# The last stage of a routed feed-forward kernel: sums of expert results by a ratio, half of them on TensorE

### What does this kernel compute?

```python
gate_topk = gate_topk / jnp.maximum(gate_topk.sum(axis=-1, keepdims=True), 1e-12)
h = jax.nn.relu(jnp.einsum('btd,edh->beth', x, W1) + b1[None, :, None, :])
expert_out = jnp.einsum('beth,ehd->betd', h, W2) + b2[None, :, None, :]
out = jnp.einsum('bte,betd->btd', gate_topk, expert_out)   # g0*y0 + g1*y1 per row
...
def _layernorm(x, axis=-1, eps=1e-05):
    m = jnp.mean(x, axis=axis, keepdims=True)
    v = jnp.var(x, axis=axis, keepdims=True)
    return (x - m) / jnp.sqrt(v + eps)
...
x = x + _layernorm(_L0_ffn_ref(_layernorm(x, axis=-1), ...), axis=-1)
```

### Which lines change?

With g0, g1 the gates of a row, the sum is formed as y0 + (g1/g0)*y1, without the weighing, and eps is replaced by eps/g0^2, so that LayerNorm gives the same. Ratio and scaled eps are computed in three more small steps with the gates. Of a unit's four rows per partition, VectorE forms rows 2 and 3 in place in SBUF; rows 0 and 1 are formed by TensorE in PSUM, as identity times y0 plus diag(ratio) times y1, in f32. The sixteen diagonal matrices are made by VectorE behind the last tile.

```diff
@@ -123,6 +123,7 @@
         minus = con[:, 3 * P + 1:3 * P + 2]
         posn = con[:, 3 * P + 2:3 * P + 3]
         gates = sb(top, "gates", [P, TOPK, NT])
+        eps_of, ratio = gates[:, 0, :], gates[:, 1, :]
         mark = sb(top, "mark", [P, TILES])
         past = sb(top, "past", [P, BLOCKS * TILES])
         tile_rows = past.rearrange("p (j b) -> p j b", b=BLOCKS)[:, :, 0]
@@ -301,11 +302,13 @@
         s_yst = [sem(f"tile_out_scattered{n}") for n in range(4)]
 
         M = 4
-        moe_banks = [psT, psA, psB, psC]
-        moe_of = lambda k, m: moe_banks[k % 4][m // 2][:, (m % 2) * D:(m % 2 + 1) * D]
+        sum_banks = [psT, psA, psB, psC]
+        sum_of = lambda q, m: (sum_banks[q % 4][m][:, 0:D] if m < 2
+                               else yp[:, 0, ds((q * M + m) * D, D)])
+        s_dg, s_ps = sem("ratio_diagonals"), sem("pairs_summed")
         s_yp = [sem(f"results_loaded{n}") for n in range(8)]
-        (s_o1, s_o2, s_st4, s_mv4, s_ve4, s_rs4, s_neg4, s_nm4, s_nrm, s_fin) = (sem(n) for n in (
-            "first_weighed", "results_added", "ln4_stats", "ln4_moments", "ln4_var_eps",
+        (s_o2, s_st4, s_mv4, s_ve4, s_rs4, s_neg4, s_nm4, s_nrm, s_fin) = (sem(n) for n in (
+            "results_added", "ln4_stats", "ln4_moments", "ln4_var_eps",
             "ln4_rstd", "ln4_neg_mean", "ln4_shift", "ln4_normed", "final_ready"))
         s_out = [sem(f"out_stored{n}") for n in range(4)]
 
@@ -338,6 +341,7 @@
         yp = sb(top, "yp", [P, TOPK, NT * D])
         nrm = sb(top, "nrm", [P, 2, M * D])
         fin = sb(top, "fin", [P, 4, M * D])
+        diag = sb(top, "diag", [P, NT // 2, P])
         st4 = sb(top, "st4", [P, 2, M, 6])
         mv4 = sb(top, "mv4", [P, 2, M, 2])
         ve4, neg4, rs4, nm4 = (sb(top, n, [P, 2, M]) for n in ("ve4", "neg4", "rs4", "nm4"))
@@ -473,22 +477,12 @@
                 act.wait_ge(s_nm4, q + 1)
                 need(act, s_fin, q - 1)
                 for m in range(M):
-                    mv = nc.scalar.activation(nrm[:, k % 2, m * D:(m + 1) * D], moe_of(k, m),
+                    mv = nc.scalar.activation(nrm[:, k % 2, m * D:(m + 1) * D], sum_of(q, m),
                                               ACT.Identity, bias=nm4[:, k % 2, m:m + 1],
                                               scale=rs4[:, k % 2, m:m + 1])
                 mv.then_inc(s_nrm, 1)
 
-            def weigh(q, k):
-                act.wait_ge(s_yp[k], 32)
-                need(act, s_nrm, q - 3)
-                if q == 0:
-                    act.wait_ge(s_ys, TILES)
-                for m in range(M):
-                    t = q * M + m
-                    nc.scalar.activation(moe_of(k, m), yp[:, 0, ds(t * D, D)],
-                                         ACT.Identity, scale=gates[:, 0, ds(t, 1)]).then_inc(s_o1, 1)
-
-            run_steps(act, NT // M, [(0, weigh), (2, norm4)], 8)
+            run_steps(act, NT // M, [(0, norm4)], 8)
 
         by_pool = lambda q: q % 3 != 2 and q < NT // M - 1
 
@@ -564,18 +558,26 @@
                       4, 4)
 
 
+            for n in range(NT // 2):
+                t = n // 2 * M + n % 2
+                nc.vector.tensor_scalar(diag[:, n, :], ident, ratio[:, t:t + 1], None,
+                                        ALU.mult).then_inc(s_dg, 1)
+
             def combine(q, k):
                 b = k % 2
-                for m in range(M):
-                    v.wait_ge(s_o1, q * M + m // 2 * 2 + 2)
-                    nc.vector.scalar_tensor_tensor(
-                        moe_of(k, m), yp[:, 1, ds((q * M + m) * D, D)],
-                        gates[:, 1, ds(q * M + m, 1)], moe_of(k, m),
-                        ALU.mult, ALU.add).then_inc(s_o2, 1)
-                for m in range(M):
-                    apart(v, (s_mv4, q * M - M),
-                          (s_o2, q * M + m + 1))
-                    nc.vector.bn_stats(st4[:, b, m, :], moe_of(k, m)).then_inc(s_st4, 1)
+                v.wait_ge(s_yp[k], 32)
+                for m in range(2, M):
+                    t = q * M + m
+                    nc.vector.scalar_tensor_tensor(sum_of(q, m), yp[:, 1, ds(t * D, D)],
+                                                   ratio[:, ds(t, 1)], sum_of(q, m),
+                                                   ALU.mult, ALU.add).then_inc(s_o2, 1)
+                need(v, s_mv4, q * M - M)
+                for m in (2, 3, 0, 1):
+                    if m < 2:
+                        v.wait_ge(s_ps, 2 * q + m + 1)
+                    else:
+                        v.wait_ge(s_o2, 2 * q + m - 1)
+                    nc.vector.bn_stats(st4[:, b, m, :], sum_of(q, m)).then_inc(s_st4, 1)
                 apart(v, (s_nm4, q - 1),
                       (s_st4, q * M + M))
                 for m in range(M):
@@ -604,7 +606,7 @@
                 k = k % 2
                 pool.wait_ge(s_mv4, M * q + M)
                 need(pool, s_nm4, q - 1)
-                nc.gpsimd.tensor_tensor(ve4[:, k], mv4[:, k, :, 1], pair(epss), ALU.add) \
+                nc.gpsimd.tensor_tensor(ve4[:, k], mv4[:, k, :, 1], eps_of[:, ds(q * M, M)], ALU.add) \
                   .then_inc(s_ve4, 1)
                 nc.gpsimd.tensor_tensor(neg4[:, k], mv4[:, k, :, 0], pair(minus), ALU.mult) \
                   .then_inc(s_neg4, 1)
@@ -692,7 +694,21 @@
                                               start=False, stop=(f == FC - 1))
                 mm.then_inc(s_y, 1)
 
+            def join():
+                for done, n in ((s_ys, TILES), (s_hr, 2 * TILES), (s_xgl, TILES)):
+                    pe.wait_ge(done, n)
+                for q in range(NT // M):
+                    pe.wait_ge(s_yp[q], 32)
+                    pe.wait_ge(s_dg, 2 * q + 2)
+                    need(pe, s_nrm, q - 3)
+                    for m in range(2):
+                        at = slice((q * M + m) * D, (q * M + m + 1) * D)
+                        nc.tensor.matmul(sum_of(q, m), ident, yp[:, 0, at], start=True, stop=False)
+                        nc.tensor.matmul(sum_of(q, m), diag[:, 2 * q + m, :], yp[:, 1, at],
+                                         start=False, stop=True).then_inc(s_ps, 1)
+
             run_steps(pe, TILES, [(0, load_code), (0, turn_rows), (1, hidden), (2, outp)], 4, 4)
+            join()
 
         def xnT_of(w):
 
@@ -1182,6 +1198,9 @@
                 jop(V_.tensor_scalar(gsum, gsum, 1e-12, None, ALU.max))
                 jop(V_.reciprocal(gr, gsum))
                 jop(V_.tensor_tensor(gates[:, :, :], gtwo, over_n(gr), ALU.mult))
+                jop(V_.reciprocal(gr, gates[:, 0, :]))
+                jop(V_.tensor_tensor(ratio, ratio, gr, ALU.mult), last=False)
+                jop(V_.scalar_tensor_tensor(eps_of, gr, LN_EPS, gr, ALU.mult, ALU.mult))
 
             n_, tl, tf, c_ = (cnt[:, n, :] for n in range(4))
             v.wait_ge(s_iota, 1)
```

### Where does the old version spend its time?

The page is one execution under the profiler, slowest core; times in us unless marked ns, Lnnn a source line. Parts: engine busy times, 40 slices in busy tenths (PEclk is TensorE's granted clock), DMA queues, the critical chain, the costliest instruction groups (busy, mean ns, idle before and its releaser), DMA issues.

```text
span 641.6 us, 13500 instructions
## 1 busy us (share of the span) xinstructions
PE 520.7 (81%) x3792; PEld 488.0 (76%) x3793; DVE 466.3 (73%) x1055; ACT 331.4 (52%) x637; POOL 344.5 (54%) x370
## 2 busy tenths in 40 slices
PE   8999899999999677778305999999999999996000
PEld 3779699999998667777204999999999999996000
DVE  6488997989898989782383776676676676773593
ACT  1652444444544332322213867677677777772493
POOL 2114674688888888787770133434334344344194
PEclk9999999999999888877555999999999999999555
DMA  9436111121222122212293223223232232321893
GB/s 319 68 66 167 34 35 34 34 67 67 67 67 67 66 67 67 66 67 67 75 234 120 68 68 100 84 81 97 69 97 81 83 98 66 98 65 61 322 339 133
DMA packets 38907, 63.02 MB, mean 98 GB/s; under 512 B 9389, under 2 KB 27696, under 8 KB 38224
## 3 DMA queue, kind: packets, MB, share of 16 engines
q1 hardware_dynamic: 30240, 42.23, 22.2%
q0 software_dynamic: 6816, 18.69, 8.7%
q10 hardware_dynamic: 1808, 1.58, 1.1%
HBM read 34.12 MB, written 26.83 MB: 95 GB/s over the span
## 4 chain that ended last, share of the span: by engine, by line
PE 55%; POOL 17%; issue 9%; DVE 3%; DMA 3%; ACT 1%; SPq 0%; DVEq 0%; POOLq 0%; ACTq 0%
PE psC L1466 10%; POOL wval L711 7%; PE psC L686 6%; PE psC L691 6%; PE psC L687 6%; POOL rows_in L849 5%; PE psA L668 3%; PE psA L669 3%; PE psA L670 3%; PE psB L670 3%; PE psB L668 3%; PE psB L669 3%; PE psT L637 3%; PE psA L1437 2%; PE psT L1500 1%
## 5 line engine op out<-in xcount | busy, mean ns | idle before, releaser
L596 POOL DMA_INDIRECT rows_back<-ysb,K x78 | 92.9, 1191 | 164.6 <-DVE K L540 148.1
L1466 PE MATMUL psC<-con,wval 128*128 128x128 f32 x896 | 117.5, 294 | 23.9 <-POOL wval L711 23.9
L1466 PEld LDWEIGHTS psC<-con,wval 128*128 128x128 f32 x896 | 114.3, 210 | 26.5 <-issue 26.3
L711 POOL TENSOR_TENSOR wval<-fw,V 128x1792 f32<-128x1792 f32 x32 | 103.1, 3244 | 16.7 <-DVE fw L1035 13.3
L849 POOL DMA_INDIRECT rows_in<-Q,slots x64 | 66.8, 1043 | 24.9 <-issue 24.6
L686 PE MATMUL psC<-w2l,hTh 128*128 x312 | 77.3, 281 | 0.9 <-issue 0.9
L687 PE MATMUL psC<-w2h,hTh 128*128 x312 | 77.1, 280 | 0.0
L521 DVE TENSOR_TENSOR w1l<-w1r,w1h 128x1024 fp32r<-128x1024 f32 x39 | 47.8, 1225 | 30.7 <-issue 29.8
L983 DVE TENSOR_TENSOR prod<-psB,K 128x1792 f32<-128x1792 f32 x32 | 64.3, 2014 | 1.9 <-ACT psB L1318 0.9
L995 DVE TENSOR_REDUCE raw<-prod 128x112 f32<-128x1792 f32 x32 | 63.2, 1999 | 0.0
L686 PEld LDWEIGHTS psC<-w2l,hTh 128*128 128x128 f32 x312 | 58.8, 188 | 1.1 <-issue 1.1
(11 more groups left out here) (209 smaller groups left out, 1256.6 us busy)
## 6 DMA issues: line engine op xcount, KB each, us to landing
xg<-rows_in SPq DMA_DIRECT2D x39, 258.0 KB, 2.8
yp<-rows_back SPq DMA_DIRECT2D x16, 512.0 KB, 5.1
xs<-in_x SPq DMA_DIRECT2D x4, 1024.0 KB, 11.2
w1r<-in_w SPq DMA_DIRECT2D x8, 512.0 KB, 3.6
w2r<-in_w SPq DMA_DIRECT2D x8, 512.0 KB
out_x<-fin SPq DMA_DIRECT2D x8, 512.0 KB, 3.3
rows_in<-fill SPq DMA_DIRECT2D x11, 258.0 KB, 5.0
rows_back<-ysb,K POOLq DMA_INDIRECT x78, 2.7
```

The costliest lines, as they stand in the source:

```text
L596: nc.gpsimd.indirect_dma_start(rows_back, bass.IndirectOffsetOnAxis(ap=xid[:, k, b:b + 1], axis=0), ysb[:, k, b, :], None).then_inc(s_yst[ ...
L711: return on.tensor_tensor(wval[:, c, lo * D:hi * D].rearrange("p (a d) -> p a d", d=DH), fw[:, c, lo * H:hi * H].rearrange("p (a o) -> p a ...
L1466: mm = nc.tensor.matmul(psW[:, (i * C + c) * P:(i * C + c + 1) * P], wval[:, c, w * D + i * P:w * D + (i + 1) * P], ident, start=(w == 0), ...
```

### How long did it take before?

| what | us |
|---|---|
| median of 3 runs (lowest, highest) | 643.99 (643.37, 644.19) |
| the profiled execution's own time / its span | 643.43 / 641.6 |
| TensorE, VectorE, ScalarE, GpSimd busy in the span | 520.7, 466.3, 331.4, 344.5 |
| last scatter of results issued | 592.26 |
| first pair of results landed | 600.1 |
| last of the 16 loads of results issued | 615.7 |
| last residual addition begins / takes | 634.34 / 1.22 |

### What was predicted before the run?

GpSimd was taken to bound the tail, with VectorE close behind; losing two waits, 1.6 us, and perhaps one long addition gave about 2 us in all. Expected 642.0 us, range 640.4 to 644.2.

### Faster or slower?

| what | before | after |
|---|---|---|
| median (lowest to highest) of 14 runs each, us | 643.55 (642.17 to 646.24) | 645.65 (644.44 to 649.5) |
| span of the profiled execution, us | 641.6 | 643.8 |

The account below looks back on a forecast made before the run.

Parts of the forecast that it names:

- GpSimd sets the pace in the last stage, VectorE is close behind: In the tail, GpSimd holds nearly everything from 608 to 632 us; VectorE is busy 9.6 of 10 us.
- GpSimd keeps its 24 us: Last stage: GpSimd's work stays 24 us, with 1.6 us per unit for the rstd and five finishes of 2.35 us.
- a cost that might vanish: GpSimd's first addition after each wait takes 1.09 us, otherwise 0.20; perhaps one of the two long additions is lost.
- Two waits of GpSimd for VectorE, 1.6 us, vanish, and later units come ahead: GpSimd loses waits of 0.68 us before 618.13 and 0.92 us before 629.42; units after unit 0 come ahead of it.
- The first unit has its moments near 604.6 us, as before: Unit 0 of the last stage: 1.8 + 1.8 us of TensorE replace ScalarE and VectorE, moments near 604.6 us.
- TensorE's clock: TensorE enters the last stage at 0.50; at its last restart it reached 0.64, then 1.00, within 8 us of work.
- The rival that the prediction named: TensorE stays at half clock, last moments at 630.5 instead of 629.3, kernel 645.2 us; slower by over 0.2%: chance 0.12.
- Diagonals and weights cost nothing: Sixteen diagonals fall into VectorE's idle 11.4 us, three small weight steps into a stretch where TensorE is the limit.
- The gain of 2 us: Last stage: GpSimd loses two waits, 1.6 us, and perhaps one of two long additions, about 2 us in all.
- the transfers are not the limit at the end: In the tail, eight units go through ScalarE, VectorE and GpSimd from 600.1 us; transfers do not limit the end.

### Why was the prediction wrong?

The main cause of the slowdown is not TensorE but where VectorE's operands lie. Before the change an addition of VectorE read one input from PSUM and one from SBUF; after it, both from SBUF. In the traces such an addition and GpSimd's instructions, which read SBUF, run one after the other. The pair of additions took up to 2.60 us instead of 0.85, and GpSimd, which sets the pace of the stage, spent 2.9 us more in its small steps (16.0 instead of 13.1 us). With one operand put back into PSUM (a copy by ScalarE) and TensorE, ratio, scaled eps and diagonals kept, the kernel took 643.65 us, as much as the kernel before (643.78 us in the same series of runs); the changed kernel had taken 645.65 us against 643.55. With both inputs in SBUF and only the result in PSUM it took 646.12 us in that same series, so it is the reading that counts.

The Trainium skill states it in "SBUF — State Buffer", section "Who interferes with whom": a VectorE instruction with two SBUF inputs contends with a GpSimd instruction that reads SBUF; the port pair that the two engines share is an exclusive lock, and the order of issue decides which one blocks. This case's traces agree: 2.58 us for the pair behind a finish, 0.38 and 0.44 us for steps that otherwise take 0.20.

The same had already stood in the trace of the kernel before, where `ve`, GpSimd's first small step (variance plus eps), took 1.09 us instead of 0.20 beside a residual addition of VectorE:

```profile
617.97 1.19 DVE L497 TENSOR_TENSOR fin<-nrm,xs 128x1024 f32<-128x1024 f32 x1
...
618.13 1.09 POOL L607 TENSOR_TENSOR ve<-mv,con 128x4 f32<-128x4 f32 x1 [0.68 <-DVE mv L582]
```

Point by point:

- **GpSimd sets the pace in the last stage, VectorE is close behind.** Right: GpSimd was busy 9.17 of 10 us after the change too.
- **"GpSimd keeps its 24 us."** This is the step that failed. The prediction took 1.6 us of small steps per unit and 2.35 us per finish as fixed; a unit with a finish went from 3.92 to 4.35 us, nearly all of it in the small steps. It counted the additions taken from VectorE and not that the others had changed the memory that they read. The sign stood in the trace of the kernel before, as shown above: `ve` took 1.09 us twice, and both times VectorE was in a residual addition of 1.19 us, also with two SBUF inputs (617.97 and 629.26 us). The prediction took that as a cost that might vanish, not as a price for each such instruction.
- **Two waits of GpSimd for VectorE, 1.6 us, vanish, and later units come ahead.** Missed: of 0.68 and 0.92 us, 0.55 and 0.55 stayed, since VectorE's additions now waited for the finish. Its busy time, in which this waiting counts, did not fall (9.60 of 10 us), though half of the additions were gone.
- **The first unit has its moments near 604.6 us, as before.** They came at 605.42 us. Of these 0.8 us, 0.45 is the later start, not shown to come from the change. The rest is in small terms: the four matmuls took 3.65 us (3.7 forecast, at half clock), but the first one began 0.22 us behind VectorE's first addition, and the moments ended 0.96 us behind the last matmul, where the forecast leaves about 0.8. From the first use of results to GpSimd's first small step it was 4.91 us, before 4.48; with all four sums on VectorE and no TensorE it was 3.55. So the sums on TensorE, at half clock, cost the first unit about 0.4 us against the kernel before.
- **TensorE's clock.** It began at 0.50 and was at 0.97 in 604 to 608 us; from the second unit on TensorE is not the limit. The rival that the prediction named (half clock to the end, 645.2 us) did not happen. That the measured 645.65 us lies near it is chance: the kernel became 2.1 us slower by another mechanism.
- **Diagonals and weights cost nothing.** Right: the diagonals took 3.24 us of VectorE at 590.4 us, in the wait for the results, and the kernel with ratio and scaled eps alone, without TensorE and diagonals, took 643.47 us against 643.78.
- **The gain of 2 us.** Even with one operand of these additions back in PSUM, so that they no longer waited for GpSimd, it did not show in the time: 643.65 us against 643.78 before. GpSimd's stretch from the first to the last small step was 1.7 us shorter, close to the forecast, but 0.87 us went into the first unit (that kernel, unlike the changed one, also waits for both of TensorE's sums before it takes statistics of either) and 0.49 into the end. There the last results landed only at 623.2 us and a finish waited 1.17 us for its output buffer, so "the transfers are not the limit at the end" did not hold once GpSimd was faster. How much these two waits cost was not measured by itself.

### What carries over to other kernels?

When a change moves an operand of VectorE from PSUM to SBUF, look at what GpSimd does in the same stretch: here an addition with both inputs in SBUF waited for GpSimd's finish, and GpSimd's small steps waited for the additions. A shorter list of work brought nothing here, because what remained had to take turns with the engine that sets the pace. A small instruction that takes several times its usual time in the profile before is worth following to what ran beside it.

### What was not expected of the hardware?

Very small GpSimd instructions (128x4) pay as well: 0.20 us becomes 0.34 to 0.44 beside VectorE additions of 128x256 with two SBUF inputs, and 1.09 us beside one of 128x1024. The pow step of 1.01 us (`rs`) took only 1.26 us when VectorE formed all four sums of a unit from SBUF.
